# Scan turns swapped: gathered branches first, row and column branches last, and C selected in fp32

### What is the reference?

```python
def _mamba(tokens, p):                      # tokens [B, 1024, 96]
    tn = (tokens - mu) * rsqrt(var + 1e-05) * lw + lb
    xh, z = split(tn @ ipw.T)               # 192 and 192 channels
    xh = silu(causal_conv4(xh) + cb)
    dbl = xh @ xpw.T                        # 12 for dt, 16 for B, 16 for C
    dt = softplus(dbl[..., :12] @ dtw.T + dtb)
    s = s * exp(dt * A) + (dt * xh) * Bm    # 1024 steps in time, 16 states a channel
    y = (sum(s * Cm) + xh * dsk) * silu(z)
    return y @ opw.T

row  = br(row_tokens, 0)
col  = transpose(br(transposed_tokens, 1))
diag = br(row_tokens[:, idx, :], 2)[:, inv_idx, :]
anti = flip(br(flipped_tokens[:, idx, :], 3)[:, inv_idx, :])
x = x + gn(x) * sigmoid((row + col + diag + anti) / 4)
```

### What does the change do?

The weights are reordered on the host so that turn 0 is diagonal and antidiagonal and turn 1 is row and column. Raw tokens of both index orders come from a new input `xt2`, gathered at the very start; group norm and layer norm are folded together on the transposed raw tokens. The row order is centred and normalised beside scan steps 3 to 9 and copied to the column order at step 10. The features of turn 0 are stored at step 64 and gathered at steps 75 to 78. The last tile goes from `y` to the image by matmuls straight from SBUF, with the rest of the image added beside steps 82 to 89. C is no longer split in bf16 parts: its rows are written twice, and `one_hot` selects one with 32-row fp32 matmuls. `total` sums over all 128 rows in steps that have no side work after them. The matmuls that only kept TensorE busy at the start and the end are dropped.

```diff
-XPW = 2 * BC + 2 * RANK + 1
+C_ROWS = [BC, 3 * BC]
+XPW = P
-SPLUS = {1: -1, 2: 15, 3: 37, 4: 47, 5: 65}
+SPLUS = {1: -1, 2: 9, 3: 37, 4: 47, 5: 65}
+ROW_AT, COL_AT = 9, 10
-CONV_AT = {at + tap: (n, tap) for n, at in enumerate([3, 7, 11, 17, 21, 25]) for tap in range(TAPS)}
+CONV_AT = {at + k: (n, taps) for n, at in enumerate([11, 14, 17, 20, 23, 26]) for k, taps in enumerate([(0, 1), (2,), (3,)])}
-PRE_AT = {82 + 2 * n + q: (n, q) for n in range(4) for q in range(2)}
+FEAT_AT, BACK_AT = 64, {75 + n: n for n in range(KT // 2)}
+PRE_AT = {82 + 4 * h + k: (h, k) for h in range(2) for k in range(4)}
-POOL_C = [26, 37, 40, 58, 61, 78, 81, 84, 87, 90, 93, 94]
+POOL_C = [26, 37, 40, 58, 61, 81, 84, 87, 90, 93, 94]
...
# TensorE, the start
+            def turn_tokens(h):
+                pe.wait_ge(gat_in[h], 16 * (KT // 2))
+                for w in range(2):
+                    for k in range(KT // 2):
+                        mm = pe.transpose(half(turn_ps[w], h)[0:C, bass.ts(k, P)], gat[:, KT // 2 * h + k, w, :], ident[:, :])
+                    mm.then_inc(turn_mm, 1)
+            def center(h):
+                for w in range(2):
+                    pe.wait_ge((turn_act, turn_dve)[w], h + 1)
+                    pe.matmul(half(xc_ps[w], h)[0:C], cdr[:, :], half(xr[:, w, :], h), start=True, stop=True).then_inc(xc_mm, 1)
...
# TensorE, C and the sum of the states
+            def one_hot(base, s, i, h, t, dst):
+                rows = slice(base, base + BC)
+                return pe.matmul(dst[LO * i:LO * i + LO], pickf[rows, s, i:i + 1].broadcast_to([BC, LO]), half(bcs[rows, t, :], h),
+                                 start=True, stop=True)
...
-                for h in range(2):
-                    mm = pe.matmul(half(crep, h), pick[:, s, :, :].rearrange("p i m -> p (i m)"), half(cpart[:, t, :], h),
-                                   start=True, stop=True)
+                for i in range(2):
+                    for h in range(2):
+                        mm = one_hot(C_ROWS[h], s, i, h, t, half(crep, h))
...
-                for h in range(2):
-                    for b in range(2):
-                        rows = slice(LO * b, LO * b + LO)
-                        mm = pe.matmul(half(acc, b)[LO * h:LO * h + LO], ident[rows, rows], half(hst[rows, g % H_RING, :], h),
+                for b in range(2):
+                    for h in range(2):
+                        own = slice(LO * b, LO * b + LO)
+                        rows = own if g + 1 in SIDE else slice(0, P)
+                        mm = pe.matmul(half(acc, b)[LO * h:LO * h + LO], ident[rows, own], half(hst[rows, g % H_RING, :], h),
                                        start=s == 0, stop=s == NS - 1)
...
# TensorE, after the last scan
-            pe.wait_ge(fe_done, KT)
-            for n in range(KT // 2):
-                keep_warm(WARM_END[n], work[:, :])
-                pe.wait_ge(back_in[n], 16 * 2)
...
+            pe.wait_ge(gated, TILE_COUNT)
+            last_tile(0, 0)
+            last_tile(0, 1).then_inc(near_mm, 1)
+            pe.wait_ge(near_mm, 3)
+            last_tile(0, 2)
+            pe.wait_ge(gated, TILE_COUNT + 1)
+            last_tile(1, 2).then_inc(near_mm, 1)
+            pe.wait_ge(near_mm, 4)
+            last_tile(1, 0)
+            last_tile(1, 1)
...
# ScalarE, the start
+                for w in range(2):
+                    act.wait_ge(shift_done, 1)
+                    act.wait_ge(xc_mm, 2 * h + w + 1)
+                    nc.scalar.activation(half(sq[:, w, :], h), half(xc_ps[w], h)[0:C], ACT.Square, bias=shift[:, :]).then_inc(sq_done, 1)
...
# GpSimd, the start
+            pool.wait_ge(idx_in, 16)
+            for kt in range(KT):
+                pool.indirect_dma_start(gat[:, kt, :, :].rearrange("p w c -> p (w c)"), None, d["xt2"],
+                                        bass.IndirectOffsetOnAxis(idx[:, kt:kt + 1], 0)).then_inc(gat_in[kt // (KT // 2)], 16)
...
# VectorE, before the first scan and in step 0
-            dve.tensor_tensor(cres[:, :], cres[:, :], cpart[:, 0, :], ALU.subtract).then_inc(csub_done, 1)
-            dve.wait_ge(brep_in[0], 32)
-            dve.tensor_tensor(dBx[:, 0, :], dtx[:, 0, :], brep[:, 0, :], ALU.mult).then_inc(first_dBx, 1)
+            dve.wait_ge(first_b_mm, 1)
+            dve.tensor_tensor(dBx[:, 0, :], dtx[:, 0, :], first_b, ALU.mult).then_inc(first_dBx, 1)
...
-                    dve.tensor_tensor(cres[2 * BC:P, :], cres[2 * BC:P, :], cpart[2 * BC:P, 0, :], ALU.subtract).then_inc(csub_done, 1)
-                    dve.wait_ge(brep_in[1], 32)
-                    dve.tensor_tensor(dBx[:, 1, :], dtx[:, 0, :], brep[:, 1, :], ALU.mult).then_inc(dBx_done, 1)
```

### What does the profiler show before the change?

How to read it: one execution, slowest core, us unless ns; L and a number is a source line. 1 busy time by engine, 2 the same in 40 slices (tenths; PEclk the granted TensorE clock), 3 DMA queues, 4 the chain that set the end, 5 groups by cost and what they waited for, 6 DMA issues and landing times. The chain is left out here.

```text
span 565.8 us, 7955 instructions; the slowest of 8 cores (552.7 to 565.8 us)
## 1 busy us (share of the span) xinstructions
PE 460.8 (81%) x2898; PEld 219.2 (39%) x2898; DVE 424.5 (75%) x423; ACT 294.6 (52%) x557; POOL 345.9 (61%) x228
## 2 busy tenths in 40 slices
PE   6994787778778577998777567978889999998996
PEld 4331111111111111453111103415767787886884
DVE  2758999999999888789999999895244346543542
ACT  2667845774564854545776344441135428652463
POOL 3177899599968899997959999882410051000400
PEclk9997799999979975589987977889899999997889
DMA  8438937566759835857745799841260000000000
GB/s 211 111 86 211 216 112 196 131 168 150 194 135 230 203 95 149 182 151 185 184 111 152 182 232 236 203 105 57 56 210 25 0 2 3 1 1 1 2 2 15
DMA packets 24327, 69.26 MB, mean 122 GB/s; under 512 B 6432, under 2 KB 8416, under 8 KB 24032
## 3 DMA queue, kind: packets, MB, share of 16 engines
q1 hardware_dynamic: 23392, 67.18, 48.1%
q0 software_dynamic: 896, 1.57, 1.2%
HBM read 66.05 MB, written 1.90 MB: 120 GB/s over the span
## 5 line engine op out<-in xcount | busy, mean ns | idle before, releaser
L956 POOL TENSOR_TENSOR m_dBx<-m_dtx,m_brep 128x1024 f32<-128x1024 f32 x94 | 219.1, 2355 | 26.1 <-DVE m_hst L1096 19.6
L744 ACT ACTIVATE m_dA<-m_dt,m_aneg 128x512 f32<-128x512 f32 x180 | 119.0, 684 | 122.8 <-DVE m_hst L1100 92.0
L1100 DVE TENSOR_TENSOR_SCAN m_hst<-m_dA,m_dBx 128x1024 f32<-128x1024 f32 x60 | 136.8, 2280 | 5.5 <-ACT m_dA L744 2.8
L521 PE MATMUL m_acc<-m_hst,ident 64*64 64x512 f32 x768 | 123.2, 717 | 14.3 <-POOL m_hst L943 6.3
L502 PE MATMUL m_crep<-m_cpart,m_pick 128*128 128x512 bf16 x168 | 59.3, 440 | 61.0 <-DVE m_hst L1076 56.2
L1076 DVE TENSOR_TENSOR m_hst<-m_hst,m_crep 128x1024 f32<-128x1024 f32 x84 | 100.6, 1198 | 8.8 <-PE m_crep L502 8.7
L1658 POOL COPY t_xw<-t_xnp 97x100 f32<-97x100 f32 (+2 forms) x66 | 15.9, 298 | 101.3 <-DVE t_xnp L1784 101.3
L502 PEld LDWEIGHTS m_crep<-m_cpart,m_pick 128*128 128x128 bf16 x168 | 10.2, 101 | 133.3 <-DVE m_hst L1076 106.1
L521 PEld LDWEIGHTS m_acc<-m_hst,ident 64*64 64x64 f32 x768 | 22.1, 148 | 68.8 <-issue 40.2
L1107 DVE TENSOR_TENSOR_SCAN m_hst<-m_dA,m_hst,m_dBx 128x512 f32<-128x512 f32 x30 | 38.5, 1283 | 1.7 <-ACT m_dA L744 0.8
L1103 DVE TENSOR_TENSOR_SCAN m_hst<-m_dA,m_dBx 128x512 f32<-128x512 f32 x30 | 36.5, 1216 | 1.2 <-POOL m_dBx L956 1.2
(11 more groups left out here) (275 smaller groups left out, 722.8 us busy)
## 6 DMA issues: line engine op xcount, KB each, us to landing
m_brep<-bc SPq DMA_DIRECT2D x192, 256.0 KB, 4.8
m_dAx<-bc SPq DMA_DIRECT2D x24, 256.0 KB, 5.4
t_table<-in_table SPq DMA_DIRECT2D x1, 1526.0 KB, 10.4
m_cw<-in_convw SPq DMA_DIRECT2D x2, 672.0 KB, 7.0
t_table<-in_table SPq DMA_DIRECT2D x1, 1045.5 KB, 12.5
m_brep<-in_x SPq DMA_DIRECT2D x2, 384.0 KB, 3.8
m_cres<-m_bcs SPq DMA_DIRECT2D x6, 128.0 KB, 3.7
feat<-m_fe SPq DMA_DIRECT2D x4, 192.0 KB, 2.8
```

Source lines behind the costliest of these rows:

```text
L521: mm = pe.matmul(half(acc, b)[LO * h:LO * h + LO], ident[rows, rows], half(hst[rows, g % H_RING, :], h), start=s == 0, stop=s == NS - 1)
L744: nc.scalar.activation(dA_half(q), half(dt[:, i % DT_RING, :], h), ACT.Exp, scale=aneg[:, t, j, s:s + 1]).then_inc(dA_done, 1)
L956: pool.tensor_tensor(dBx[:, g % B_RING, :], dtx[:, i % DTX_RING, :], brep[:, g % R_RING, :], ALU.mult).then_inc(dBx_done, 1)
L1100: dve.tensor_tensor_scan(out, dA[:, a:a + L], inp, 0.0, ALU.mult, ALU.add).then_inc(scan_done, 1)
```

### How fast was the old version?

| what | value |
|---|---|
| time, median of 3 | 563.73 us (563.42 to 564.12) |
| the profiled execution: its own time, its span | 567.6 us, 565.8 us |
| busy over the span: PE, DVE, ACT, POOL | 460.8, 424.5, 294.6, 345.9 us |
| first scan begins on DVE | 47.82 us |
| 48 to 387 us (scans): busy DVE, POOL, PE, ACT | 320.7, 298.9, 256.9, 190.3 us |
| granted PE clock, 200 to 250 us | 0.63 of full speed; DVE busy 40.8 of 50 us there |
| granted PE clock, 388 to 411 us and 411 to 566 us | 0.93, 0.95 |
| ACT passes over 96x512 in the first 18 us | 6, of 0.59 to 0.68 us |

### Did it help?

Run time went up by 7.8%.

The changed kernel takes 608.62 us (603.53 to 610.41, 4 runs) beside 563.92 us (563.42 to 565.35) for the kernel before: a ratio of 1.078, 95% interval 1.069 to 1.087. It is slower by 45 us where 552.5 was forecast. In some executions of a kernel one half of the chip runs at a lower clock and slower; ratios and intervals leave these out, so they differ a little from the quotient of two medians.

A forecast was written before the change was run, and what follows sets the result against it. Bound by one dependent chain before the first scan, VectorE in the scan steps, a DRAM round trip after the last; 563.7 - 14 + 3 - 1 + 1 gave about 552.5 us, range 544 to 561.

The forecast's parts named there:

- The tail: From last gate to end of statistics: some 10 us instead of 24 without the DRAM round trip, minus 14 us.
- The scans: The 96 scan steps: minus 1 us for VectorE's operations and plus 1 us allowed for heavier TensorE work.
- mostly hides: In the scans: fp32 selection of C at 1.3 us a step mostly hides in 3.5 us steps; plus 1 us allowed.
- The minus 1 us for VectorE's own work: Inside the scans: VectorE loses two operations of 1.25 us and gains one product of 1.2, minus 1 us.
- The full-row sums: In the scans: about a third of the steps sum over full columns, taking up to twice the time.
- The start: Before and in the first scan: two token orders normalised behind a gather, 14 ScalarE passes for 6, plus 3 us.
- The strongest way to the other side: Low-clock TensorE overruns steps, every second costing VectorE 0.4 us: 572 us if in most, 565 in half; slower 0.07.
- the 6 of that sentence: The start's cost in the case of TensorE overrunning steps at a low clock: 6 us instead of 3.

### Why was the prediction wrong?

The kernel went from 563.9 to 608.6 us, ratio 1.078 (1.069 to 1.087), where about 552.5 had been forecast (the terms of the sum add up to 552.7). The main cause is the new selection of C: 32-row fp32 matmuls in place of 128-row bf16 ones. With C selected in bf16 over 128 rows and all else as changed, the kernel took 570.9 us, 1.007 times (1.003 to 1.010) the kernel before, which took 567.9 us beside it. What is left of the change then nearly cancels: by the median core, 16 us more at the start, 5.5 more in the scans and 14.5 less in the tail.

**The tail was right.** The forecast took 14 us off the stretch from the last gate to the statistics, from 24 to about 10 us, by dropping the store and the gathers through DRAM. It went from 24.1 to 9.2 us. Nothing of this gain was lost later; the rest of the span behind it changed by -1.1 us.

**The scans were wrong, and this decided it.** The step that failed was that fp32 selection costs TensorE about 1.3 us a step, that a step lasts 3.5 us, and that this "mostly hides", with plus 1 us allowed. The size was right as a mean (106.0 us / 85 = 1.25 us), and so was the hiding at the full clock: selection, a sum over 64 rows and one tap of the convolution then take 1.0 us each. At half clock the same three take 5.7 us, and 7.4 where two taps are packed together, and this does not hide in 3.5. VectorE's waits for C went from 8.7 to 39.7 us, and the slowest core's scans from 339.5 to 378.0 us (by the median core from 336.2 to 360.7, and 341.7 with the bf16 selection over 128 rows). The minus 1 us for VectorE's own work held (busy for 424.5 and then 423.3 us). The forecast read the bf16 selection and the fp32 sum at a mean of both clocks, and reckoned with no change in what clock is granted where.

**That the change would move the clock was missed.** Issuing each old bf16 selection twice in the kernel before gave TensorE nearly the new load (94.5 us on C), and took 1.004 times as long (0.999 to 1.009), with the granted clock in the scans up from 0.89 to 0.93. In the changed kernel, bf16 selection from 32 rows instead of 128, with the same instruction count and durations (370 to 632 ns against 376 to 636), took 595.8 us instead of 570.9, the clock down from 0.93 to 0.85. Doubling the 128-row selection there took 578.5 us, with the clock at 0.95. So by ratios the rows alone cost 4.4 points and the TensorE time alone 1.3, of 7.1 that the new selection costs in all; the other 1.4 were not separated. Why fewer rows go with a lower clock stays open. The mean clock of the changed kernel, 0.90, is not below that of the kernel before, 0.89, and its median core is at the half level for about as long, 69 us of the scans against 66. What differs is what that time costs: VectorE is idle for 19.4 us of it instead of 7.4, and for 39 instead of at most 11 on the worst cores. Before, part of the low clock lay in steps with nothing beside them (0.75 to 0.91 from 300 to 340 us, VectorE still busy for 9.96 of every 10 us); now it lies under the convolution and the output, where one core stood at 0.50 from 112 to 136 us while VectorE worked for 14.6 of those 24 us. With the bf16 selection over 128 rows it was 37 us at half and 5.4 idle, over 32 rows 94 and 16.8.

The granted clock in these stretches is 0.50 or 1.00, that is 1.2 or 2.4 GHz, and a mixture of the two in longer ones. The Trainium skill, TensorE: Matmul & The Clock Gate, section "What's actually happening", says that the throttled clock is the default, that activity releases it, and that how busy the engine has been decides between the two states it lists. The two levels agree with this trace. That busyness decides agrees with the fall after 4 us in which TensorE was busy for 1.36. But TensorE read busy for all 24 us of the low stretch, and changing only the rows moved the clock of the scans by 0.08. Here the busy time that the profile shows did not tell what clock was granted, and the measurement decides.

**The full-row sums were read as a cost.** The forecast counted summing over 128 rows as up to twice the time in a third of the steps. That size was right: 1.94 us against 1.09 at the full clock, in 35 of 96 steps. But with the sums kept to 64 rows the clock in the scans was 0.77 instead of 0.90, and the scans of the median core took 382.3 us instead of 360.7. The slowest core took 621.4 us, though its lowest run, 612.7, is close to the changed kernel's 608.6. The full-row sums were no cost in this kernel, and by the median core a gain. Whether it is their rows or their longer time that holds the clock up, this does not tell.

**The start was mis-sized.** The forecast had plus 3 us on the first scan; it was plus 15 by the median core (49.5 to 64.3). It counted the ScalarE passes rightly (14 of about 0.6 us where there were 6) but not what stands between them. In the trace the two halves of the tokens run one after the other: transposes, copies, centring, squares, variances, logarithm and exponential of half 0, and then all again for half 1, so that the last normalised tokens come at 35.4 us instead of 18.7. TensorE's first token matmul came at 17.6 us, behind 9.7 us of waiting for the gather. Loading the tokens in stored order by a plain DMA instead of the gather moved the first scan to 60.3 us, so the gather's share is 4 us. A further cost lies at the end of the chain: the projection to B, C and dt stands behind the weights of turn 1 in TensorE's order and begins at 47.8 us, and ScalarE waits 4.8 us for it where it waited 1.6. No run took that wait away alone.

**The strongest way to the other side was named, and priced too low.** It was the right one: TensorE at a low clock not finishing selection, sum and side work in a step. It was given 0.4 us in every second step, and 572 us at the most. The slowest core has 39.7 us in 20 waits, the longest of 4.9, and the start cost 15 and not the 6 of that sentence.

### What carries over to other kernels?

Price TensorE work that is to hide in a step at both granted clocks, and ask at each stage which one it will have: here 3.05 us a step hid in 3.5, and 5.7 did not. Look at how many rows of the array a matmul uses, beside how long it takes; swapping 128-row matmuls for 32-row ones of equal time cost 4.4%, and in this kernel sums over full rows where half would do did not cost what their longer time suggests. A front chain that is cut in halves gains only if the halves overlap: write down the engine order before adding up passes.

### What did the runs show of the hardware that had not been expected?

Equal TensorE time gave different clocks. 32-row and 128-row bf16 matmuls of 512 columns both took about 0.37 us a record at full clock and 0.63 at half, yet the stretch of scans had a mean clock of 0.85 with the first and 0.93 with the second. More work over full rows raised it (0.93 to 0.95 with the selection doubled, 0.89 to 0.93 in the kernel before), and sums over half the rows, which are also shorter, lowered it (0.90 to 0.77).

The cores of one run part ways through it: in the same program and at the same time one core spent 264 to 306 us at the full clock and another at half, and the first ended at 572.2 us and the other at 605.2. With the 128-row selection all eight ended within 564.4 to 568.9 us.

Small tiles ran side by side: the eight records of a 32-row fp32 selection, each of 0.587 us or more, took 1.09 us together at the full clock, as the eight records of a sum in four 64-row blocks did, where the eight of a sum over all 128 rows took 1.94. The Trainium skill, TensorEngine Tiling (Array Packing), section "Key Properties", says that tiles work independently and may run matmuls in parallel; by these rows the trace agrees. In bf16, four records of a selection took 0.62 us together over 32 rows and over 128, so what fewer rows cost there came with the clock.
